# Attention of a two-layer decoder block: a batch of heads' transposed score unit put in front of the plain score unit in four of the five rounds

### Which function is being tuned?

```python
c_kv = x @ W_dkv.T
q = (x @ W_dq.T @ W_uq.T).reshape(B, T, nh, hs).transpose(0, 2, 1, 3)
q_lat = jnp.einsum('bhtd,hdl->bhtl', q, k_eff)
attn = jnp.einsum('bhtl,bsl->bhts', q_lat, c_kv) / math.sqrt(hs)
attn = jnp.where(causal_mask[None, None], -jnp.inf, attn)
attn = jax.nn.softmax(attn, axis=-1)
ctx = jnp.einsum('bhts,bsl->bhtl', attn, c_kv)
y = jnp.einsum('bhtl,hld->bhtd', ctx, v_eff).transpose(0, 2, 1, 3).reshape(B, T, C)
```

### What does the change do?

In group G, the order of TensorE's units before was s0, t4 of the former group, s1, t0, s2, t1, s3, t2, s4, t3 (s of group G + 1, t of group G). It becomes t4 of the former group, s0, s1, t0, t1, s2, t2, s3, t3, s4. The list that hands out the three slots changes in the same way. The two pieces of the former group's values stay behind s1 and behind the pair of s3 and t2. The orders of VectorE, ScalarE and GpSimd, and the work itself, are as before.

```diff
@@ score_units
         for u in range(NU):
-            if G < NGROUPS - 1:
-                units.append(("queries", G + 1, u))
-            if u > 0:
-                units.append(("keys", G, u - 1))
-            elif G > 0:
-                units.append(("keys", G - 1, NU - 1))
+            scores = [("queries", G + 1, u)] if G < NGROUPS - 1 else []
+            turned = [("keys", G, u - 1)] if u > 0 else [("keys", G - 1, NU - 1)] if G > 0 else []
+            units += scores + turned if u == 1 else turned + scores
     units.append(("keys", NGROUPS - 1, NU - 1))
@@ TensorE's group
+                if G > 0:
+                    t_unit(G - 1, NU - 1)
                 s_unit(G + 1, 0)
                 if G == 0:
                     keep_warm(6, 6)
-                if G > 0:
-                    t_unit(G - 1, NU - 1)
...
                 if not last and g == 1:
                     k_piece(b + 1, 6)
+                t_unit(G, 1)
                 s_unit(G + 1, 2)
-                t_unit(G, 1)
                 if not last and g == 0:
                     norm_piece(b + 1, 6)
+                t_unit(G, 2)
                 s_unit(G + 1, 3)
-                t_unit(G, 2)
                 if G > 0:
                     values(G - 1, VALUE_TILES[2:]).then_inc(S["av_psum"], 1)
...
+                t_unit(G, 3)
                 s_unit(G + 1, 4)
-                t_unit(G, 3)
                 if G > 0:
                     tokens_first(G - 1)
```

### Where does the old version spend its time?

The page is one execution under the profiler, slowest core; times in us unless marked ns, Lnnn a source line. Parts: engine busy times, 40 slices in busy tenths (PEclk is TensorE's granted clock), DMA queues, the critical chain, the costliest instruction groups (busy, mean ns, idle before and its releaser), DMA issues.

```text
span 398.5 us, 6468 instructions
## 1 busy us (share of the span) xinstructions
PE 373.2 (94%) x2394; PEld 242.8 (61%) x2394; DVE 284.4 (71%) x770; ACT 224.7 (56%) x312; POOL 142.5 (36%) x264
## 2 busy tenths in 40 slices
PE   8998999999999999999979999999898798999991
PEld 7575766676665766666444566474653545758761
DVE  6886677668777778788476616457298979998576
ACT  7655565566665566567613430684889885234430
POOL 7722223332332422347232102202016042668851
PEclk9999999999999999999998999999999899999998
DMA  3525744267777612200000000000000000000012
GB/s 96 173 74 163 247 142 147 71 203 164 167 167 170 214 59 61 61 1 2 0 2 1 1 2 2 0 2 0 0 0 2 1 0 2 1 1 2 0 27 80
DMA packets 16440, 24.93 MB, mean 63 GB/s; under 512 B 2315, under 2 KB 6539, under 8 KB 16408
## 3 DMA queue, kind: packets, MB, share of 16 engines
q1 hardware_dynamic: 16408, 24.51, 21.9%
HBM read 17.17 MB, written 7.34 MB: 61 GB/s over the span
## 4 chain that ended last, share of the span: by engine, by line
PE 68%; DVE 18%; ACT 7%; issue 4%; POOL 2%; POOLq 0%; DVEq 0%
PE ps L1453 13%; PE ps L1285 10%; PE ps L1461 9%; PE ps L1308 9%; PE ps L1263 7%; PE ps L1473 4%; PE ps L1317 2%; PE ps L1276 2%; ACT probs L613 2%; DVE hid L1086 2%; DVE negmax L775 2%; PE ps L1293 1%; PE ps L1203 1%; DVE negmax L778 1%; DVE negmax L772 1%
## 5 line engine op out<-in xcount | busy, mean ns | idle before, releaser
L613 ACT ACTIVATE probs<-ps 128x1024 f32<-128x1024 f32 x80 | 81.9, 1024 | 61.0 <-PE ps L1285 60.3
L1285 PE MATMUL ps<-qm,km 128*128 128x512 f32 (+3 forms) x256 | 59.6, 345 | 3.8 <-DVE negmax L776 2.1
L395 POOL TENSOR_SCALAR_AFFINE_SELECT probs<-probs 128x256 f32<-128x256 f32 (+1 forms) x80 | 36.2, 453 | 73.0 <-ACT probs L613 73.0
L1263 PE MATMUL ps<-km,qm 128*128 128x512 f32 (+3 forms) x256 | 60.0, 346 | 0.7 <-POOL vx L383 0.5
L1285 PEld LDWEIGHTS ps<-qm,km 128*128 128x128 f32 x256 | 39.0, 189 | 19.4 <-issue 9.6
L1263 PEld LDWEIGHTS ps<-km,qm 128*128 128x128 f32 x256 | 40.6, 189 | 13.1 <-issue 6.1
L1453 PE MATMUL ps<-tiles,rw 128*128 128x512 f32 x96 | 45.2, 599 | 0.5 <-DVE xc L1064 0.5
L1308 PE MATMUL ps<-probs,vx 128*32 128x256 f32 (+3 forms) x512 | 41.9, 439 | 0.2
L772 DVE TENSOR_REDUCE negmax<-ps 128x2 f32<-128x1024 f32 x32 | 38.9, 1219 | 3.2 <-PE ps L1270 2.5
L775 DVE TENSOR_REDUCE negmax<-ps 128x2 f32<-128x768 f32 x32 | 30.6, 955 | 11.5 <-PE ps L1276 10.8
L1461 PEld LDWEIGHTS ps<-rw,hid 128*128 128x128 f32 x256 | 31.3, 200 | 5.0 <-ACT hid L729 1.6
(11 more groups left out here) (188 smaller groups left out, 668.6 us busy)
## 6 DMA issues: line engine op xcount, KB each, us to landing
qm<-qk_stacks SPq DMA_DIRECT2D x14, 384.0 KB
qk_stacks<-qk_hi SPq DMA_DIRECT2D x16, 256.0 KB, 5.2
tw_sb<-in_tw SPq DMA_DIRECT2D x8, 512.0 KB, 7.0
km<-qk_stacks SPq DMA_DIRECT2D x56, 48.0 KB
rw<-in_restw SPq DMA_DIRECT2D x4, 664.5 KB, 4.8
qk_stacks<-qk_lo SPq DMA_DIRECT2D x8, 256.0 KB, 5.1
xs<-in_x SPq DMA_DIRECT2D x4, 256.0 KB, 3.5
out<-tiles SPq DMA_DIRECT2D x4, 256.0 KB, 2.3
```

The lines of the kernel that those rows point to most:

```text
L395: pool.affine_select(out=v[:, :, 0:P], in_=v[:, :, 0:P], pattern=[[0, n], [1, P]], compare_op=ALU.is_ge, fill=0.0, base=0, channel_multipl ...
L613: act.activation(probs[:, G % 2, u * UNIT:(u + 1) * UNIT].rearrange("p (a n) -> p a n", a=2), bank(2 * slots["keys", G, u], 2), ACT.Exp, s ...
L1263: pe.matmul(s[:, c:c + w], qm[:, n, 0, i * P:(i + 1) * P], km[:, n * HG + j, 0:w], start=(c % 512 == 0), stop=False)
L1285: last = pe.matmul(s[:, c:c + w], km[:, n * HG + j, i * P:(i + 1) * P], qm[:, n, 1, T - w:T], start=True, stop=True)
```

### How long did it take before?

| what | us |
|---|---|
| median of 3 runs | 402.4 (402.38 to 402.43) |
| the profiled execution's own time | 400.23 |
| its span | 398.5 |
| TensorE matmuls busy | 373.2 (94%) |
| VectorE busy | 284.4 (71%) |
| ScalarE busy | 224.7 (56%) |
| GpSimd busy | 142.5 (36%) |

### What was expected?

TensorE was taken to bound attention, losing time waiting for slots. At most 9.6 us won, less 2.7 us in batches' first groups and 0.5 us at max_rows, gives 6.4 us less: 396.0 us, range 393.3 to 399.5.

### Faster or slower?

Run time went down by 1.0%.

The kernel takes 399.08 us (median of 13 runs) against 404.46 us for the kernel before on the same chips; the ratio is 0.9899, with a 95% interval of 0.9865 to 0.9933, so about 1.0% or 4 us less. The ratio compares the fast executions of both kernels and is not the quotient of the two medians, which is 0.9867. The profiled execution of the kernel after took 398.15 us with a span of 396.4 us, against 400.23 and 398.5 us before. Lines of the file move up by 3: t units are now line 1282, s units line 1260, exponentials line 610, the values line 1305, max_rows line 1290.

What follows compares the result with a forecast made beforehand.

Steps and rivals of the forecast that it cites:

- Step 1: In attention, transposed units' weight loads waited 8.0 us for VectorE's maxima; nearly all of that should go.
- Step 2: In attention, score units' weight loads waited 3.3 us for exponentials; half, about 1.6 us, should go.
- Step 3: In the slot hand-over, each unit has more than the needed reduction or exponential ahead, so nearly all 8.0 us go.
- Step 4: In a batch's first group, layer norm delays s1's maxima and s2 waits: 0.9 us in each of three, 2.7 us lost.
- Step 5: At a group's end, max_rows has one unit less between itself and the last maxima: 0.5 us lost.
- Step 6: Behind attention, the remaining part of the kernel should just start earlier.
- The strongest way to a slower kernel: s0 and s1 paired, max_rows close behind s4: TensorE waits 0.8 us in 15 groups, 12 us, 404.8 us; slower 0.06.

### Why the forecast had the right direction and too large a size

**Measured outcome and its main cause.** In what follows s0 to s4 are a group's score units and t0 to t4 its transposed units; max_rows is the step that transposes the group's maxima. The forecast was 402.4 to 396.0 us, 6.4 us less. The change brought a ratio of 0.9899 (0.9865 to 0.9933), about 4 us; the two traces show 3.0 us less in attention and 2.1 us less in the span. The time was won where transposed units had waited 8.0 us for VectorE's maxima. More than half of what that should have brought was lost to ScalarE: with the exponentials of the first two transposed units cut to half their columns, the attention from the second to the last max_rows took 145.59 us instead of 150.36, so 4.8 us of the kernel after are its chain of exponentials. The same cut on the kernel before changed nothing (152.82 against 152.96 us). With ScalarE out of the way the new order is therefore worth 152.82 - 145.59 = 7.2 us, close to the 6.4 us that were forecast for the kernel; as it stands it is worth 152.96 - 150.36 = 2.6 us there, and 0.4 us more in the first group. The new order has a pause of 0.21 us ahead of each group's second piece of values, which costs nothing that shows: from t2 to t3 the same work took 2.29 us with it (exponentials cut to half) and 2.29 us without it (values moved between t2 and s3), and 2.66 us in the kernel after, where s3 waits for the exponential of t1.

**Step 1, the waits of the transposed units are TensorE's own time and go: right.** None waits for maxima after the change. In the kernel before, shorter maxima alone took 4.3 us of these waits away and 4.4 us of the attention.

**Step 2, half of the score units' 3.3 us of waits for exponentials goes as well: wrong.** 2.4 us of them stayed, 1.6 us came in front of transposed units, where there had been none, and so the waits for exponentials rose to 4.0 us. In the old order the 3.3 us were also worth only 0.1 us as long as the waits for maxima stood: with shorter exponentials in the kernel before, the next unit only waited longer for the maxima, 6.8 instead of 5.6 us. A wait that a later one on the same stream takes up has no price. What they would be worth with the waits for maxima gone, in the old order, no run shows.

**Step 3, every unit that takes over a slot "has more than the needed reduction or exponential in front of it": this is the step that failed.** It holds for the transposed units that take over slots from VectorE. It fails for t2 and s3, which take the slots of t0 and t1 from ScalarE, because each exponential was set beside the units in front of its own waiter, and not beside the exponential ahead of it on ScalarE. t0 and t1 leave TensorE together; the exponentials begin at 89.75 us and run as a chain of 2.94 us for three, so the second ends about 1.96 us later, at 91.71 us, and s3 loads at 91.75 us. TensorE has only s2 and t2 to do meanwhile. These waits, 0.18 + 0.26 us in a group, bring the plain interval to 10.17 us, where the kernel with short exponentials had neither and took 9.68 us. The Trainium skill has on its page "Perfetto Trace Analysis", section "Optimizing Scalar/DVE Operations", that engines that aren't saturated can still cause bubbles on others; the trace agrees, ScalarE is busy for 6.13 of the 10.17 us and TensorE's weight loads wait 0.44 us for it.

**Step 4, s2 waits for the late maxima of s1 in a batch's first group, 0.9 us in each of three: right in kind, much too large.** The forecast took off 2.7 us. It waits 1.1 us in three times, 0.4 us at most, and in the group at 109 us its products start 1.16 us behind those of t0, where a plain group needs 1.04, so hardly 0.1 us was lost there. VectorE had waited 0.83 us for the reciprocal deviations ahead of the layer norm before the change (at 110.56 us) and doesn't any more, so the maxima of s1 end 1.11 us after t0 begins instead of 1.66 us; and s2 stands behind a pair of transposed units of about 1.04 us, not behind one of 0.7 us.

**Step 5, 0.5 us for max_rows close behind the last maxima: about right,** 0.9 us in two waits, where one of 0.3 us stood before.

**Step 6, the part behind attention just starts earlier: mostly.** It took 214.40 us before and 215.31 us after in the two traces. What differs is the granted clock from 200 to 225 us, 0.93 before and 0.86 after, where TensorE has gaps. The last section says why this isn't laid on the change.

**The strongest way to a slower kernel,** 0.8 us of waits for VectorE in each group behind the pair of score units, didn't come: a plain group waits for no maxima at all.

### What carries over to other kernels?

When slots are handed round among units that two engines empty, line up each emptying engine's own queue, not only the distance from one unit to its next holder: two units in a row for the same engine make the second one's release late by a whole instruction. Before adding up the waits of a stream, ask which of them is followed by a wait for something that doesn't move; as long as that one stands, the ones before it have no price. If an order leaves a wait for ScalarE, a piece of independent work put just ahead of the waiter (here the values) can cover it, without a shorter exponential: plain interval 10.17 to 9.77 us, in five of seven; in the other two a new wait for VectorE's maxima took it back.

### What did the runs show of the hardware?

The granted clock behind attention varies from execution to execution. Right behind attention TensorE has gaps (2.4 us busy of the 5 us from 205 us on, before), and in or behind them its clock falls to the lower of its two levels, 1.2 instead of 2.4 GHz, for a while: the windows of 10 us there show it. (In the kernel after with the values moved between t2 and s3, the granted clock was 0.50, the lower level, from 205 to 210 us throughout.)

```profile
205.00:215.00 10.00, 7.41 (x36) 3.04 (x35) 8.32 (x41) 1.97 (x4) 2.41 (x5) 0.83 0.00 0
```

```profile
203.00:213.00 10.00, 8.44 (x35) 3.63 (x36) 7.21 (x39) 1.97 (x4) 2.40 (x4) 0.66 0.00 0
```

The first is before, the second after. Over the traces of the six kernels the stretch behind the last max_rows took 212.9, 214.4, 215.3, 216.9, 217.2 and 217.5 us, and the granted clock from 200 to 225 us was 1.00, 0.93, 0.86, 0.81, 0.73 and 0.75. That the three kernels with the shortest attention stand last is suggestive, but each is one execution. Over the 19 executions of the kernel before that were timed with the experiments the mean clock was 0.981, over the 13 of the kernel after 0.979, so a part that the change causes is not shown and stays open. At like clock the two kernels compare well: at 0.979 the kernel before took 401.7 to 402.2 us and the seven executions after at that clock 398.4 to 399.5, at 0.987 399.95 to 400.24 and 396.95 us (a single one). That is 3 us, as the attention in the traces says; the kernel before also has a cluster of executions at 404 to 405 us (most at 0.983, where the kernel after took 398.2 and 398.3 us). Eight of the 13 executions behind its median of 404.46 us are at 404 us or more, which lifts the measured gain to about 4 us. No run here shows the cause of that cluster.

An exponential of 1024 columns took 1.02 us and two of 512 columns 1.09 us together, so half the columns cost a little more than half the time.
